# Skip products, four idle products and the first five totals placed elsewhere in TensorE's order

### What is the reference?

```python
A = -exp(A_log)                                  # 256 x 16
def step(h, inp):
    u_t, dt_t, b_t, c_t = inp
    h = exp(dt_t[..., None] * A) * h + (dt_t * u_t)[..., None] * b_t[:, None, :]
    y = einsum('bds,bs->bd', h, c_t)
    return (h, y)
...
y = ys + xc * D_skip
y = y * silu(z)
return y @ out_proj_w
```

### What does the change do?

TensorE's order in the scan stage is changed; no other engine's program is touched. The skip products of the first sequence are issued right after `spread(0)`. Four products with the identity, into a bank that no one reads in that state, are issued after `spread(1)`. The totals of units 0, 1, 2, 3, 4 are issued at units 1, 2, 4, 5, 6, where they stood at units 3, 4, 5, 6, 7; from unit 8 on the order is as it was.

```diff
+FIRST_TOTALS = {1: 0, 2: 1, 4: 2, 5: 3, 6: 4}
+HOLD = 4
...
+            def hold():
+
+                pe.wait_ge(rows_taken, B)
+                for _ in range(HOLD):
+                    mm(bank_f, ident, U[B - 1][:, :], start=True, stop=True, skip_group_check=True)
+
             pe.wait_ge(dt_made, 2)
+            spread(0)
             pe.wait_ge(skip_set, 1)
-            spread(0)
+            begin_total(0)
             for n in range(NS * B):
                 g, s = divmod(n, NS)
                 ahead = n + 2 if n % RING == APART - 1 else n + 1
                 if n % RING < APART and ahead < NS * B:
                     spread(ahead)
-                if s == LAG:
+                if n == 0:
+                    hold()
+                if g >= 1 and s == LAG:
                     begin_total(g)
-                if n >= LAG:
+                if n in FIRST_TOTALS:
+                    total(FIRST_TOTALS[n])
+                elif n >= LAG + len(FIRST_TOTALS):
                     total(n - LAG)
```

### What does the profiler show before the change?

How to read it: one execution, slowest core, us unless ns; L and a number is a source line. 1 busy time by engine, 2 the same in 40 slices (tenths; PEclk the granted TensorE clock), 3 DMA queues, 4 the chain that set the end, 5 groups by cost and what they waited for, 6 DMA issues and landing times.

```text
span 393.6 us, 3989 instructions
## 1 busy us (share of the span) xinstructions
PE 341.5 (87%) x1220; PEld 177.0 (45%) x1220; DVE 330.0 (84%) x501; ACT 224.9 (57%) x352; POOL 251.6 (64%) x181
## 2 busy tenths in 40 slices
PE   0799999999999997599987886588979978889997
PEld 0343667777667432133322432233525324336366
DVE  6797897584567973959999999989999999999672
ACT  2599888853323988427543453658534666544511
POOL 4543562341224002549999998999999999988510
PEclk9999999999999998579999999999999999999999
DMA  8300000000000005213224432233332344313001
GB/s 258 113 0 1 2 0 2 2 2 0 0 2 1 0 13 163 89 57 91 96 80 124 114 110 91 70 107 110 114 98 82 108 116 120 111 54 108 0 0 55
DMA packets 17575, 26.19 MB, mean 67 GB/s; under 512 B 1801, under 2 KB 6418, under 8 KB 17554
## 3 DMA queue, kind: packets, MB, share of 16 engines
q1 hardware_dynamic: 16210, 24.79, 20.4%
q10 hardware_dynamic: 1344, 1.14, 1.0%
HBM read 24.61 MB, written 1.31 MB: 66 GB/s over the span
## 4 chain that ended last, share of the span: by engine, by line
PE 46%; DVE 21%; POOL 12%; issue 10%; ACT 9%; DMA 1%; POOLq 0%; DVEq 0%; ACTq 0%
DVE SCR L1217 13%; PE PS L315 8%; PE PS L322 7%; POOL SCR L1409 5%; ACT PS L884 5%; DVE SCR L1205 4%; PE PS L563 3%; PE PS L408 3%; POOL XI L1409 3%; PE PS L413 3%; POOL SCR L1424 3%; PE PS L517 2%; PE PS L369 2%; PE PS L370 2%; PE PS L309 2%
## 5 line engine op out<-in xcount | busy, mean ns | idle before, releaser
L1217 DVE TENSOR_TENSOR_SCAN SCR<-PS,SCR 128x1024 f32<-128x1024 f32 x64 | 144.9, 2278 | 3.5 <-ACT PS L884 2.4
L884 ACT ACTIVATE PS<-DT,nega 128x511 f32<-128x511 f32 x128 | 82.9, 680 | 77.0 <-DVE SCR L1217 76.7
L1409 POOL TENSOR_TENSOR SCR<-SCR,PP 128x1024 f32<-128x1024 f32 x43 | 101.4, 2368 | 10.9 <-DVE SCR L1217 10.9
L563 PE MATMUL PS<-SCR,eye 128*128 128x512 f32 x176 | 85.1, 607 | 5.3 <-POOL SCR L1409 5.2
L1205 DVE TENSOR_TENSOR SCR<-DU,PS 128x1024 f32<-128x1024 f32 x48 | 57.5, 1198 | 7.2 <-PE PS L532 5.6
L1424 POOL TENSOR_TENSOR SCR<-DU,XI 128x512 f32<-128x512 f32 x32 | 40.9, 1280 | 26.9 <-DMA XI<-bc_rows 26.9
L563 PEld LDWEIGHTS PS<-SCR,eye 128*128 128x128 f32 x176 | 32.7, 193 | 41.4 <-issue 29.9
L1409 POOL TENSOR_TENSOR XI<-SCR,PP 128x1024 f32<-128x1024 f32 x20 | 47.4, 2376 | 5.6 <-DVE SCR L1217 5.6
L563 PE MATMUL PS<-XI,eye 128*128 128x512 f32 x80 | 38.0, 598 | 1.2 <-POOL XI L1409 1.2
L1333 POOL TENSOR_SCALAR rstd<-moments 128x4 f32<-128x4 f32 x19 | 4.5, 237 | 44.0 <-DVE moments L998 43.2
L537 PE MATMUL PS<-H,sel 128*128 128x512 bf16 x36 | 13.9, 385 | 15.2 <-DVE SCR L1205 14.9
(11 more groups left out here) (182 smaller groups left out, 606.7 us busy)
## 6 DMA issues: line engine op xcount, KB each, us to landing
PP<-bc_rows SPq DMA_DIRECT2D x64, 256.0 KB, 3.1
XI<-bc_rows SPq DMA_DIRECT2D x16, 256.0 KB, 3.3
out_dram<-X SPq DMA_DIRECT2D x3, 256.0 KB, 3.6
ffn_int<-in_ffn_dram ACTq DMA_DIRECT2D x1, 576.0 KB, 8.4
X<-in_x_dram SPq DMA_DIRECT2D x2, 256.0 KB, 3.8
X<-in_x_dram ACTq DMA_DIRECT2D x2, 256.0 KB, 6.1
sel<-in_sel_dram SPq DMA_DIRECT2D x1, 512.0 KB
att<-in_att_dram SPq DMA_DIRECT2D x1, 256.0 KB, 6.5
```

Of the source, the lines that this page charges most:

```text
L563: last = mm(bank_y[:, h, :], ident, term_ring[n % TERMS][:, h, :], start=False, stop=(n % NS == NS - 1), skip_group_check=True)
L884: last = activation(decay_ring[n % 2][:, h, 1:T], DT[g][:, h, 1:T], ACT.Exp, scale=nega[:, NS * h + s:NS * h + s + 1])
L1217: ve.tensor_tensor_scan(flat(state_ring[r]), flat(decay_ring[r % 2]), flat(drive_ring[r]), 0.0, ALU.mult, ALU.add).then_inc(scanned, 1)
L1409: gp.tensor_tensor(term_ring[n % TERMS], state_ring[r], c_ring[r].unsqueeze(1).to_broadcast([P, DH, T]), ALU.mult).then_inc(weighed, 1)
```

### How fast was the old version?

| | before |
|---|---|
| time, median of 3 | 395.15 us (394.89 to 396.56) |
| time of the profiled execution | 395.38 us |
| its span | 393.6 us |
| PE busy | 341.5 us (87%) |
| DVE busy | 330.0 us (84%) |
| POOL busy | 251.6 us (64%) |
| ACT busy | 224.9 us (57%) |
| DVE scans, L1217, x64 | 144.9 us, 2278 ns each |
| POOL weighing, L1409, all | 148.8 us, about 2370 ns each |
| PE totals, L563 | 123.1 us |

### What was expected?

The prediction took VectorE and, a little later, GpSimd to bound the stage. From 395.15 us it took off 4.1 us for the drive's wait and added 0.1, giving about 391.2 us, range 389.8 to 393.0.

### What happened to the run time?

The kernel after the change took 390.49 us (median of four runs, 390.12 to 390.84) where the kernel before, run beside it, took 395.02 us (394.2 to 396.56).

What follows compares the result with a forecast made beforehand.

Steps and rivals of the forecast that it cites:

- The bound: Scan stage: VectorE and, a little later, GpSimd limit it, busy 69.41 and 68.34 of 70 us from 190 to 260 us.
- The drive of unit 5: VectorE's drive at 173.46 us was to start near 169.3 us, 4.1 us less.
- The sum: Whole kernel: 395.15 - 4.1 + 0.1 = about 391.2 us.
- 0.1 given back: Behind the removed wait: GpSimd taking over as limit may cost 0.3 us, smaller spread waits may win some; summed as +0.1.
- The clock: TensorE in the scan stage's first units: expected to stay at the upper level, with pauses of mostly under 0.5 us.
- the pause of 1.43 us: TensorE early in the scan stage: after it TensorE runs at 0.50, busy only 2.07 of the next 6.90 us.
- The way to the other side: Clock falls before 160.3 us, spread and total take 5.8 us against 3.4, about 395.7 us; slower by over 0.5%: chance 0.04.
- the pause of about 1 us: TensorE before the spread due at 160.3 us: idle products end near 159.3 us; the clock might fall after it.

### Why was the prediction right?

The main cause: TensorE's clock stood at 0.50 from 154.6 to 171.7 us, through the first units of the scan stage, in which it had little to do (2.07 us of work in 6.90). The skip products (which begin the sum over the states) and the first total, which stand in its order ahead of the spread of unit 5, took 3.78 and 3.06 us there, and VectorE, whose next product (the drive of unit 5) needs that spread, stood 4.14 us. The change keeps TensorE busy, the clock is up from 157.0 us on, and the wait is gone. The number that shows it: with all real products left in their old places and eight idle products (products with the identity that no one reads) put into the pauses, skip products and first total took 1.98 and 1.88 us, the wait was 0.26 us, and the kernel took 391.58 us against 395.28, which is 3.7 of the 4.5 us. These are three of four runs: one took 397.35 us at a lower mean clock (0.974 against 1.00), and has no trace. Less filling does not do it: the new order without idle products took 395.61 us, the old order with six of them 395.02 us.

Point by point:

- The bound. The prediction said that VectorE and GpSimd limit the stage and that nearly all of the wait reaches the end. It does: the first output products start 4.87 us earlier, and both engines are as full from 190 to 260 us as before.
- The drive of unit 5. It was put near 169.3 us and started at 169.45.
- The sum, 4.1 us less with 0.1 given back, was short. The measured gain is 4.5 us between the medians and 4.9 us between the profiled executions. The missing term is a second wait of 0.75 us for a spread, 13 us later, which the prediction mentioned as something that might be won and did not add. With the totals three units late it is there in all five traces; with the first totals earlier and the clock up it is gone. A reason that fits is that TensorE is then no longer behind its work: with eight idle products in the old order it had no pause from 163.8 us to that wait, with the change it has pauses again from 168.5 us on. GpSimd gave nothing back.
- The clock. "I expect the clock to stay up" failed as it was put. It fell at 153.6 us, with TensorE busy without a pause, so the pause of 1.43 us that the prediction named is not needed for a fall. The skip products took 3.37 us in place of 1.9. That did no harm: the spread behind them was due only at 159.3 us, and the clock was back at 157.0. The prediction had not worked out this slack, so here it was right by luck: the next spread, behind the idle products, ended some 0.2 us before the drive that needed it.
- The way to the other side (the clock falls anyway near 160 us and the time is about 395.7 us) is real. Without the four idle products the clock fell at 160.7 us in the trace, totals took 3.78 us, drives waited 6.1 us in all, and the kernel took 395.61 us. The prediction gave it little chance, and with the change as it is it did not happen: the pause of about 1 us that was expected ahead of the third spread did not open, because the skip products ran at the lower level, everything behind them slid by some 2 us, and the idle products ran right up to that spread at 161.41 us. The pause was also put too long: four idle products at the prediction's own 1.9 us a pair end near 159.7 and not 159.3 us (they took 3.70 us). In the old order with eight idle products, where the clock had not fallen before, the pause was 0.68 us, and the clock stayed up behind it.
- What the prediction did not see is how easily the clock is lost again: in the old order with six idle products it was up at 157 us, but with no totals between the spreads it fell again at 164 us, and the time was 395.02 us, no gain.
- What neither the prediction nor a run looked at is VectorE's own order. From unit 4 on its program has the drive of a unit ahead of the scan of the unit before, so in those 4.14 us it stood for the drive of unit 5 while the scan of unit 4 had its drive (made at 167.1 us) and its decay (at 167.3 us) ready. That scan takes 2.28 us; moved ahead, it might have filled about half of the wait (an estimate; it was not tried), and GpSimd's wait of 3.99 us was for just this scan.

### What carries over to other kernels?

When a stage begins with a few dependent units in which TensorE has little to do, look at its granted clock there, and at which products stand ahead of the first one that another engine waits for: they are paid at the lower clock. Fill the pauses up to the time at which the next real product is due, with real work that can be moved first, and check in the trace that the clock also stays up behind the filling. Idle products take time of their own (3.70 us for four here), so what stands behind them must still come in time: here the spread behind them ended some 0.2 us before the drive that needed it. And run each such kernel several times: where the filling was thin, runs of one kernel lay 5 us apart.

### What did the runs show of the hardware?

- The clock can fall while TensorE is busy without a pause: at 153.6 us in the kernel after, 0.81 in the window from 153 to 154 us with PE busy for 1.00 of it (second row below, behind one for the 3 us before).

```profile
150.00:153.00 3.00, 3.00 (x10) 1.22 (x8) 0.89 (x2) 2.28 (x3) 0.00 (x0) 1.00 0.34 81
153.00:154.00 1.00, 1.00 (x3) 0.52 (x3) 0.61 (x1) 0.72 (x1) 0.00 (x0) 0.81 0.77 258
```

The 3 us before were dt products with 9 rows and a spread with 16. The same products up to that point gave no fall in the execution with eight idle products.

- Behind the same pause the clock falls in one execution and not in another. Before the spread at about 238 us TensorE stands for 2.38 us; in the kernel before the clock stays at 1.00 from 190 to 260 us, in the kernel with the old order and six idle products it falls at 239.1 us and is 0.84 from 240 to 250 us (first row: kernel before; second: the other).

```profile
240.00:250.00 10.00, 6.29 (x15) 2.30 (x14) 10.00 (x7) 5.91 (x11) 8.94 (x9) 1.00 0.23 81
240.00:250.00 10.00, 7.91 (x15) 2.72 (x15) 10.00 (x7) 6.17 (x12) 9.22 (x9) 0.84 0.27 81
```

Where the filling is thin the times scatter: 392.06 to 397.32 us without the idle products, against 390.12 to 390.84 us for the change as it is. That the clock makes this scatter is argued, since each kernel has one trace. The Trainium skill, "TensorE: Matmul & The Clock Gate", section "Part 1: The HAM clock gate", says that the monitor behind the clock runs free of the kernel, so that the same kernel changes level at different products from run to run. These traces agree only in part. Five kernels have the same TensorE program up to the first products behind the dt products; in four of them the clock fell 0.3 to 0.5 us after these products began, which is nearly the same place each time, and in the fifth it did not fall. Whether the place shifts between runs of one kernel was not traced.

- Being busy does not bring the clock back at once. Without the idle products TensorE was busy from 161 us on, with spreads of 16 rows and totals over 128 rows, and the clock stayed at 0.50 until about 178 us. In the kernel after it was back at 157.0 us, behind skip products over all 128 rows. What makes the difference was not tried.
